# Four-layer graph network: the recurrence of the second layer runs in waves, with other layers' work in its ticks

## Chip, cores and metric
One core of a Trainium2 chip. The metric is the device time of one execution in microseconds, lower is better. Before the change three runs took 1012.2, 1012.52 and 1014.38 us; the median is 1012.52.

## The reference
64 graphs of 128 nodes with 128 features go through four layers, each added to its input after a layer norm and a ReLU. All tensors are fp32.

```
h = relu(layernorm(x)); x += L0(h)   # u = adj * exp(e_i + f_j); rows of u sum to 1; out = u @ (h W + b)
h = relu(layernorm(x)); x += L1(h)   # five steps of a GRU: m = h @ weight[l]; agg = (adj != 0)^T @ m; h = gru(agg, h)
h = relu(layernorm(x)); x += L2(h)   # d (adj + I) d @ h, times W^T, plus b, relu; d = rowsum^-0.5
h = relu(layernorm(x)); x += L3(h)   # 8 heads: softmax over leaky masked logits, values, projection, sigmoid
```

A GRU step is r = sigmoid(i_r + h_r), z = sigmoid(i_z + h_z), n = tanh(i_n + r * h_n), h = n + z * (h - n). Five steps follow each other for a graph; different graphs have nothing to do with each other in any layer.

## The kernel before
Four graphs make a group, so there are 16 groups, and a tile is 128 partitions by 512 columns (four graphs of 128). Everything stays in SBUF. Each engine has its own program; semaphores order them, and within an engine the order of the text is the order of execution. `sweep` (L50) writes such an order: it takes stages with offsets and goes through the groups, one after the other, so that a stage of offset 2 works two groups ahead.

The stretches come one after the other. First layer, for all 16 groups: normalise (`ln_stats` L420 and on, the power on GpSimd, `ln_apply` on ScalarE), transpose h and adjacency, project (`project`), exponentials (`exps`, L779), `aggregate`, `finish` (L537, small divisions and the new x). Then the second layer's first aggregation for all groups (`b_agg`). State and aggregate of every group lie in `hT_all` and `gT_all`.

Then the recurrence: step 0 of groups 0 to 15, step 1 of groups 0 to 15, and so on, 80 ticks. In a tick TensorE does 18 products of 512 columns (`gate_products`, L1069, through the helper `three`; each fp32 value is split in a high and a low part, three products each), then the aggregation of the tick two before (`c_agg`, L1108) and the four transposes of the new state of the tick before (`c_trans`, L1088). In the last step the aggregation falls away. VectorE casts and subtracts for the high and low part of h (`split_h`, L569), makes the candidate's input (`candidate`, L601, two operations), the new state (`new_state`, L590) and the low part of g (`low_g`). ScalarE has the two Sigmoids and the Tanh and copies out of PSUM: `keep_nat`, `keep_g`, `keep_h`, `high_g`. GpSimd computes (h - n) * z in two operations (`h_minus_n`).

Then the convolution for all groups (`d_trans`, `add_self` L628, `d_agg`, `d_project`, `scale_o`, `add_b2`, `relu_add`), and the third normalisation of three groups. After it keys and queries of group 0, ten DMAs that put their rows in place (`place_rows`, L301), and the attention: 128 units (a head of a group each), a tick per unit. The values of a group are made in eight chunks of 512 columns and kept by ScalarE (`keep_V`, L922), five ticks into the group before; two whole sets of values alternate.

ScalarE's functions need their table loaded. The compiler places the loads, and the trace has three: ahead of the first layer (which uses Exp), ahead of the first Sigmoid of the recurrence, and ahead of the first Exp of the attention.

## Time and profile before
| | us |
|---|---|
| median of the runs | 1012.52 |
| the profiled execution | 1015.05 |
| its span, first to last instruction | 1013.1 |
| TensorE busy | 918.2 (91%) |
| VectorE busy | 880.9 (87%) |
| ScalarE busy | 776.0 (77%) |
| GpSimd busy | 637.7 (63%) |

The names in rows: PE is TensorE's products, PEld its weight loads, DVE VectorE, ACT ScalarE, POOL GpSimd, SP the engine that issues DMAs. A row of a timeline gives the start, the duration, engine, line of the code, operation, what it writes and reads, how many such operations in a row are merged, and in brackets the idle time before it and what ended that. Products overlap each other in the pipe, so the distance of two starts says more than a duration. A product of fp32 data, not split, appears as two instructions: four graphs give eight.

### The profile page before, as it was taken

Reading aid. Unit: us, or ns where it says so; the run is one execution under the profiler, and the core shown is the slowest. Engines: PE = TensorE matmul, PEld = TensorE weight load, DVE = VectorE, ACT = ScalarE, POOL = GpSimd, SP = SyncE. Lnnn points to the kernel's source line nnn. Section 1 sums busy time; section 2 is a strip of 40 time slices with the busy share of each in tenths; the row PEclk is TensorE's granted clock in tenths of the full one; section 3 lists DMA queues with packets and bytes.
Section 4 is the critical chain, followed back from the end, with each engine's and each line's share of the span. In section 5 each row is a group of like instructions: output and inputs, shape, how many; then the busy total and the mean of one; then the engine's idle time right before and its main releaser. Section 6 shows DMA issues by size and latency. Waiting matters only on the chain.

```text
span 1013.1 us, 18718 instructions
## 1 busy us (share of the span) xinstructions
PE 918.2 (91%) x5433; PEld 771.8 (76%) x5433; DVE 880.9 (87%) x2781; ACT 776.0 (77%) x1581; POOL 637.7 (63%) x560
## 2 busy tenths in 40 slices
PE   4777789999999999999999968579999999999997
PEld 3666568888888888888888768468877778877886
DVE  4698879999999999999889999668888778888885
ACT  3699766776767667676776659778898999889996
POOL 2387534454545545454566647568888888888896
PEclk9799999999999999999999979889999999999999
DMA  6241000000000000000000022000000010000000
GB/s 198 63 129 30 1 1 1 1 1 1 1 1 1 1 1 2 1 1 1 1 1 22 1 67 81 23 25 24 25 26 26 25 44 27 25 25 26 26 25 22
DMA packets 48139, 25.36 MB, mean 25 GB/s; under 512 B 2852, under 2 KB 47607, under 8 KB 48039
## 3 DMA queue, kind: packets, MB, share of 16 engines
q1 hardware_dynamic: 46768, 23.44, 8.1%
q8 instruction: 45, 0.74, 0.3%
q10 hardware_dynamic: 1078, 0.53, 0.2%
q14 instruction: 56, 0.45, 0.1%
q0 software_dynamic: 192, 0.20, 0.1%
HBM read 18.92 MB, written 4.19 MB: 23 GB/s over the span
## 4 chain that ended last, share of the span: by engine, by line
PE 48%; POOL 23%; DVE 9%; ACT 8%; issue 8%; SPq 1%; DMA 1%; POOLq 0%; DVEq 0%; ACTq 0%
PE ps L1065 11%; PE ps L1067 11%; PE ps L1066 11%; POOL edges L396 11%; POOL gT_all L389 6%; PE ps L1118 6%; PE ps L1097 4%; POOL edges L389 4%; ACT work L744 3%; DVE bn L426 2%; PE ps L1187 1%; ACT hT_all L878 1%; ACT work L790 1%; DMA hT_all<-in_L_gnn_fc_w 1%; DVE mv L432 1%
## 5 line engine op out<-in xcount | busy, mean ns | idle before, releaser
L371 POOL TENSOR_TENSOR work<-hT_all,work 128x512 f32<-128x512 f32 x80 | 121.3, 1517 | 211.0 <-ACT work L835 211.0
L1065 PE MATMUL ps<-split,gru_w 128*128 128x512 f32 x480 | 198.0, 412 | 1.8 <-DVE split L580 1.8
L1067 PE MATMUL ps<-split,gru_w 128*128 128x512 f32 x480 | 190.4, 397 | 0.0
L1066 PE MATMUL ps<-split,gru_w 128*128 128x512 f32 x480 | 190.3, 397 | 0.0
L1187 PE MATMUL ps<-hT_all,edges 128*128 128x128 f32 x1024 | 141.2, 281 | 11.2 <-ACT edges L913 10.9
L1187 PEld LDWEIGHTS ps<-hT_all,edges 128*128 128x128 f32 x1024 | 125.4, 191 | 22.4 <-ACT edges L913 19.9
L396 POOL TENSOR_TENSOR edges<-edges,small 128x512 f32<-128x512 f32 x128 | 134.6, 1052 | 10.8 <-DVE small L665 10.8
L835 ACT ACTIVATE work<-work,gate_b 128x512 f32<-128x512 f32 x80 | 57.8, 723 | 103.5 <-DVE work L612 103.5
L580 DVE TENSOR_TENSOR split<-hT_all,split 128x512 fp32r<-128x512 f32 x80 | 120.1, 1501 | 7.7 <-ACT split L810 5.5
L660 DVE TENSOR_REDUCE small<-edges 128x4 f32<-128x512 f32 x128 | 86.9, 679 | 41.0 <-ACT edges L907 40.6
L349 POOL TENSOR_TENSOR rstd<-ve,half 128x4 f32<-128x4 f32 x64 | 66.3, 1036 | 81.3 <-DVE ve L436 60.7
L375 POOL TENSOR_TENSOR work<-work 128x512 f32<-128x512 f32 x80 | 112.1, 1401 | 6.3
L1067 PEld LDWEIGHTS ps<-split,gru_w 128*128 128x128 f32 x480 | 90.7, 189 | 22.4
L1065 PEld LDWEIGHTS ps<-split,gru_w 128*128 128x128 f32 x480 | 90.6, 189 | 20.8 <-DVE split L580 2.0
L1066 PEld LDWEIGHTS ps<-split,gru_w 128*128 128x128 f32 x480 | 91.0, 190 | 18.2
L578 DVE CAST split<-hT_all 128x512 fp32r<-128x512 f32 x64 | 94.0, 1469 | 0.1
L389 POOL TENSOR_TENSOR edges<-edges 128x512 f32<-128x512 f32 x64 | 66.7, 1042 | 42.5 <-ACT edges L901 41.9
L827 ACT ACTIVATE work<-ps,gate_b 128x512 f32<-128x512 f32 x80 | 55.2, 690 | 36.1 <-PE ps L1067 36.1
L1171 PE MATMUL ps<-ident,edges 128*128 128x128 f32 x512 | 78.3, 275 | 2.0 <-POOL edges L396 1.9
L1171 PEld LDWEIGHTS ps<-ident,edges 128*128 128x128 f32 x512 | 61.3, 140 | 24.5 <-POOL edges L396 12.4
L389 POOL TENSOR_TENSOR gT_all<-gT_all 128x512 f32<-128x512 f32 x64 | 71.1, 1110 | 12.9 <-ACT gT_all L901 10.4
L913 ACT ACTIVATE edges<-ps 128x512 f32<-128x512 f32 x128 | 75.5, 590 | 3.9 <-PE ps L1171 3.3
(168 smaller groups left out, 2336.1 us busy)
## 6 DMA issues: line engine op xcount, KB each, us to landing
gT_all<-in_adj SPq DMA_DIRECT2D x32, 256.0 KB, 2.9
x_all<-in_x SPq DMA_DIRECT2D x16, 256.0 KB, 3.3
work<-in_adj SPq DMA_DIRECT2D x16, 256.0 KB, 2.8
out_x<-x_all SPq DMA_DIRECT2D x16, 256.0 KB, 2.6
gru_w<-split SPq DMA_DIRECT2D x64, 4.0 KB
gru_w<-gru_w SPq DMA_DIRECT2D x64, 4.0 KB
hT_all<-in_L_gnn_fp_w ACTq DMA_DIRECT2D x1, 512.0 KB, 8.2
hT_all<-in_L_gnn_fc_w SPq DMA_DIRECT2D x1, 512.0 KB, 9.5
```

Of the source, the lines that this page charges most:

```text
L371: pool.tensor_tensor(flat(diff[:, b]), hT_all[:, g], flat(cand_n[:, b]), ALU.subtract).then_inc(c_d, 1)
L375: pool.tensor_tensor(diff[:, b], diff[:, b], gate_z[:, b], ALU.mult).then_inc(c_zd, 1)
L389: pool.tensor_tensor(X_of(u), X_of(u), along(max_of(u)), ALU.subtract).then_inc(u_Z, 1)
L396: pool.tensor_tensor(P_u[:, u % 4], E_u[:, u % 4], along(sm(h, 3)), ALU.mult).then_inc(u_P, 1)
L578: dve.tensor_copy(split[:, b, 0], hT_all[:, g]).then_inc(c_hhi, 1)
L580: dve.tensor_tensor(split[:, b, 1], hT_all[:, g], split[:, b, 0].bitcast(F32), ALU.subtract).then_inc(c_hsp, 1)
L660: dve.tensor_reduce(sm(u, 2), E_u[:, u % 4], AX.X, ALU.add).then_inc(u_s, 1)
L1065: pe.matmul(ps[:, bank], hi, split[:, b, src], start=start, stop=False)
L1066: pe.matmul(ps[:, bank], lo, split[:, b, src], start=False, stop=False)
L1067: return pe.matmul(ps[:, bank], hi, split[:, b, src + 1], start=False, stop=stop)
L1171: last = pe.transpose(ps[:, 2 + u % 2, j * P:(j + 1) * P], P_u[:, u % 4, j], ident[:, :])
L1187: last = pe.matmul(ps[:, 4 + b, j * P:(j + 1) * P], A_u[:, u % 4, j], V[:, b, j, h * P:(h + 1) * P], start=False, stop=(h == HEADS - 1), s ...
```

## The change
The recurrence runs in four waves of four groups (`WAVE`): five steps of groups 0 to 3, then of groups 4 to 7, and so on, still 80 ticks. A group's next step comes four ticks later instead of sixteen. The first layer and the first aggregation of groups 4 to 15 are placed in the ticks, one group in five ticks, stage by stage (`first_at`); so is the convolution of groups 0 to 10 (`conv_at`). Only groups 0 to 3 have their first layer before tick 0, and groups 11 to 15 their convolution from tick 77 on. Keys, queries and rows of group 0 are made in ticks 65 to 70, its values in ticks 80 to 83.

The new state is written in place (`h_of`), the high and low parts of h and g are kept per group in `splits` instead of being made ahead of each tick: the cast on VectorE becomes a copy on ScalarE (`high_h`), `keep_h` and `keep_g` fall away, `high_g` and `low_g` read PSUM. The pre-activation is written over the reset gate. First layer and convolution have one buffer for each of their tiles instead of two, and inside the ticks they share PSUM banks 6 and 7; `claim` makes each writer of a bank wait until the one before has been read. The copy of the transposed adjacency goes from ScalarE to VectorE. The second layer's first transposes and aggregation are one stage (`second_h`), followed by three copies on ScalarE and two subtractions on VectorE (`first_high`, `first_low`). In the attention values lie in half sets of four heads, three in rotation (`V_of`), and `VALUES_FROM` goes from 5 to 7. Loads of x and adjacency follow the ticks.

```diff
+WAVE = 4
+WAVE_TICKS = WAVE * STEPS
+C_TICKS = NG * STEPS
+FIRST_TICK = -11
+LATE = 11
+LAST_TICK = C_TICKS + 7
...
+def step_at(t):
+
+    if not 0 <= t < C_TICKS:
+        return None
+    wave, r = divmod(t, WAVE_TICKS)
+    step, i = divmod(r, WAVE)
+    return wave * WAVE + i, step
+
...
+def first_at(t, offset):
+
+    s = t - offset
+    if -9 <= s < WAVE - 9:
+        return s + 9
+    k = (s + 1) // 5 + WAVE
+    if s >= -1 and (s + 1) % 5 == 0 and k < NG:
+        return k
+    return None
+
...
+def conv_at(t, offset, late):
+
+    for k in range(NG):
+        if k < LATE:
+            at = WAVE_TICKS * (k // WAVE) + WAVE_TICKS + 2 + 5 * (k % WAVE) + offset
+        else:
+            at = C_TICKS - 3 + (k - LATE) + late
+        if at == t:
+            return k
+    return None
+
...
+        def V_of(g, j, half):
+
+            return V_sets[(2 * g + half) % 3][:, 4 * j:4 * j + 4]
...
+            return 5 - g % 2 if g else 6
...
+        def conv_banks(g):
+            return (6, 7, 6) if g < LATE else (2, 3, g % 2)
...
+            def low_h(t):
+
+                g, l = step_at(t)
+                if l == STEPS - 1:
+                    return
+                dve.wait_ge(c_hhi, kept(t))
+                dve.wait_ge(c_z, t + 1)
+                dve.tensor_tensor(h_lo(g), h_of(g), h_hi(g).bitcast(F32), ALU.subtract).then_inc(c_hlo, 1)
+            def low_g(t):
+
+                g, l = step_at(t)
+                if l == STEPS - 1:
+                    return
+                dve.wait_ge(c_ghi, kept(t))
+                dve.tensor_tensor(g_lo(g), ps[:, 5], g_hi(g).bitcast(F32), ALU.subtract).then_inc(c_glo, 1)
...
+            def first_low(g):
+
+                dve.wait_ge(b_hhi, g + 1)
+                dve.tensor_tensor(h_lo(g), ps[:, 6], h_hi(g).bitcast(F32), ALU.subtract).then_inc(b_hlo, 1)
+                dve.wait_ge(b_ghi, g + 1)
+                dve.tensor_tensor(g_lo(g), ps[:, 7], g_hi(g).bitcast(F32), ALU.subtract).then_inc(b_glo, 1)
...
+                if step_at(t - 3):
+                    low_g(t - 3)
+                k = first_at(t, 8)
+                if k is not None:
+                    first_low(k)
+                k = first_at(t, 2)
+                if k is not None:
+                    keep_adjT(k)
+                if step_at(t):
+                    candidate(t)
+                if step_at(t - 1):
+                    new_state(t - 1)
+                if step_at(t - 2):
+                    to_x(t - 2)
+                    low_h(t - 2)
+                k = conv_at(t, -2, 3)
+                if k is not None:
+                    add_self(k)
+                k = first_at(t, 5)
+                if k is not None:
+                    finish(k)
+                    ln_stats(ln_b, k, a_x1, k + 1)
+                k = conv_at(t, 0, 0)
+                if k is not None:
+                    ln_stats(ln_d, k, c_x2, k + 1)
+                k = first_at(t, -1)
+                if k is not None:
+                    ln_stats(ln_a, k, x_ld[k], 16)
...
+            def first_high(g):
+
+                act.wait_ge(b_T, g + 1)
+                act.activation(h_of(g), ps[:, 6], ACT.Copy).then_inc(b_hk, 1)
+                act.activation(h_hi(g), ps[:, 6], ACT.Copy).then_inc(b_hhi, 1)
+                act.wait_ge(b_g, g + 1)
+                act.activation(g_hi(g), ps[:, 7], ACT.Copy).then_inc(b_ghi, 1)
...
+                if step_at(t - 3):
+                    high_g(t - 3)
+                k = first_at(t, 8)
+                if k is not None:
+                    first_high(k)
+                k = first_at(t, 4)
+                if k is not None:
+                    exps(k)
+                k = first_at(t, 2)
+                if k is not None:
+                    keep_hT(k)
+                k = conv_at(t, 3, 3)
+                if k is not None:
+                    keep_HT(k)
+                if step_at(t - 2):
+                    keep_nat(t - 2)
+                if step_at(t):
+                    reset(t)
+                k = first_at(t, 7)
+                if k is not None:
+                    second_apply(k)
+                k = first_at(t, 1)
+                if k is not None:
+                    first_apply(k)
+                k = conv_at(t, 2, 2)
+                if k is not None:
+                    conv_apply(k)
+                if step_at(t):
+                    candidate_and_update(t)
+                k = conv_at(t, 4, 4)
+                if k is not None:
+                    scale_o(k)
+                if step_at(t - 1):
+                    high_h(t - 1)
+                k = heads_ln_at(t, 2)
+                if k is not None:
+                    heads_apply(k, range(GW))
+                if t == C_TICKS + 2:
...
+            def claim(bank, until, value):
+
+                if free[bank]:
+                    pe.wait_ge(*free[bank])
+                free[bank] = (until, value)
...
+                if step_at(t):
+                    gate_products(t)
+                k = conv_at(t, 4, 4)
+                if k is not None:
+                    conv_project(k)
+                if step_at(t - 2):
+                    state_aggregate(t - 2)
+                if step_at(t - 1):
+                    state_transposes(t - 1)
+                k = first_at(t, 7)
+                if k is not None:
+                    second_h(k)
+                k = first_at(t, 4)
+                if k is not None:
+                    aggregate(k)
+                k = first_at(t, 3)
+                if k is not None:
+                    project(k)
+                k = first_at(t, 1)
+                if k is not None:
+                    adj_transposes(k)
+                    h_transposes(k)
+                k = conv_at(t, -3, 3)
+                if k is not None:
+                    conv_transposes(k)
+                k = conv_at(t, 2, 3)
+                if k is not None:
+                    conv_aggregate(k)
+                if t == 65:
+                    transpose_he(0)
+                if t == 67:
+                    keys_and_queries(0)
+                if C_TICKS <= t < C_TICKS + 4:
+                    for c in range(2):
+                        values(0, 2 * (t - C_TICKS) + c)
+
+            for t in UNIT_TICKS:
                 g, h = divmod(t, HEADS)
                 if 0 <= t < UNITS:
                     logits(t)
-                if h == 3 and 0 <= g + 1 < NG:
+                if h == 3 and 0 <= g < NG - 1:
                     keys_and_queries(g + 1)
                 if 0 <= t - 5 < UNITS:
...
```

## Rows read from the trace of the kernel before
**Rows 1.** stretches of the span: busy us of each engine, granted clock, DMA
```profile
32.70:139.60 106.90, 77.18 (x577) 68.41 (x577) 90.16 (x470) 96.22 (x266) 65.41 (x61) 0.96 0.18 53
139.60:581.10 441.50, 441.37 (x2261) 364.03 (x2262) 424.93 (x517) 302.41 (x525) 231.91 (x159) 1.00 0.01 2
581.10:662.00 80.90, 53.34 (x353) 48.68 (x351) 64.46 (x254) 59.21 (x164) 44.61 (x37) 0.83 0.19 54
662.00:1013.10 351.10, 330.99 (x2156) 278.08 (x2156) 286.19 (x1472) 308.43 (x607) 288.38 (x284) 0.99 0.10 27
```

**Rows 2.** timeline of PE in an ordinary tick: start, us, engine, line, operation
```profile
303.53 1.05 PE L1118 MATMUL ps<-edges,work 128*128 128x128 f32 x8
304.55 0.66 PE L1097 MATMUL ps<-ident,work 128*128 128x128 f32 x4
304.96 0.48 PE L1065 MATMUL ps<-split,gru_w 128*128 128x512 f32 x1
310.69 0.48 PE L1065 MATMUL ps<-split,gru_w 128*128 128x512 f32 x1
```

**Rows 3.** the same timeline in a last-step tick
```profile
553.52 0.48 PE L1065 MATMUL ps<-split,gru_w 128*128 128x512 f32 x1
557.82 0.60 PE L1097 MATMUL ps<-ident,work 128*128 128x128 f32 x4
558.17 0.48 PE L1065 MATMUL ps<-split,gru_w 128*128 128x512 f32 x1
```

**Rows 4.** waits from 200 to 500 us: total us, times, longest
```profile
PEld ps L1097 <- DVE work L599: 8.1, 50, 0.2
```

**Rows 5.** timeline of ACT in the first layer
```profile
41.47 0.28 ACT L783 ACTIVATE gT_all<-ps,c 128x4 f32<-128x4 f32 x1
42.96 1.64 ACT L744 ACTIVATE work<-x_all,nmr,rstd 128x128 f32<-128x128 f32 x4
```

**Rows 6.** timeline of PE in the first layer
```profile
42.21 1.06 PE L1044 MATMUL ps<-work 128*128 128x130 f32 x8
43.10 1.06 PE L1034 MATMUL ps<-W0e,work 128*128 128x130 f32 x8
```

**Rows 7.** timeline of DVE in the last-step tick
```profile
555.97 0.75 DVE L608 SCALAR_TENSOR_TENSOR work<-ps,gate_b,work 128x512 f32<-128x512 f32 x1 [0.28 <-ACT work L827]
...
557.36 0.68 DVE L599 TENSOR_TENSOR work<-work 128x512 f32<-128x512 f32 x1
```

**Rows 8.** timeline of ACT around its two table loads
```profile
138.03 1.28 ACT L827 ACT_TABLE_LOAD   x1
142.07 0.69 ACT L827 ACTIVATE work<-ps,gate_b 128x512 f32<-128x512 f32 x1 [2.76 <-PE ps L1067]
...
666.65 1.28 ACT L907 ACT_TABLE_LOAD   x1
667.95 0.63 ACT L907 ACTIVATE edges<-edges 128x512 f32<-128x512 f32 x1
```

**Rows 9.** timeline of DVE, operations with two SBUF inputs
```profile
300.85 1.67 DVE L580 TENSOR_TENSOR split<-hT_all,split 128x512 fp32r<-128x512 f32 x1
...
643.94 1.23 DVE L451 SCALAR_TENSOR_TENSOR nmr<-mv,rstd 128x4 f32<-128x4 f32 x1 [0.91 <-POOL rstd L349]
```

**Rows 10.** timeline of POOL, the same times and one alone
```profile
300.61 1.36 POOL L375 TENSOR_TENSOR work<-work 128x512 f32<-128x512 f32 x1
...
583.43 1.27 POOL L375 TENSOR_TENSOR work<-work 128x512 f32<-128x512 f32 x1
```

**Rows 11.** timeline of DVE: `finish` and statistics
```profile
43.30 0.16 DVE L542 COPY small<-ps 128x4 f32<-128x4 f32 x1 [2.91 <-PE ps L1044]
...
44.17 1.12 DVE L554 SCALAR_TENSOR_TENSOR x_all<-ps,small,work 128x128 f32<-128x128 f32 x4
...
45.62 0.86 DVE L426 BATCH_NORM_STATS2 bn<-x_all 128x6 f32<-128x128 f32 x4
```

**Rows 12.** timeline of PE, first logits
```profile
662.01 0.79 PE L1164 MATMUL ps<-split,gru_w 128*128 128x512 f32 x1 [5.81 <-DMA gru_w<-gru_w]
```

More of the change, by code:

```diff
@@ L22 @@
 LOW = 32
[L23 removed]
+VALUES_FROM = 7
 KQ = LOW + HEADS
@@ L711, in _ @@
+            for t in UNIT_TICKS:
                 g, h = divmod(t, HEADS)
@@ L893, in _ @@
[L893 to L895 removed]
+                    last.then_inc(ln_e.s_h, 1)
             def leaky(u):
@@ L1009, in _ @@
             pe.wait_ge(a_ycol, 1)
-            def transposes(g, b, layer=0):
-                t = g + NG * layer
-                pe.wait_ge(ln_h, t + 1)
-                back(pe, a_hT, t)
-                for j in range(GW):
-                    last = pe.transpose(ps[:, 0, j * P:(j + 1) * P], h_s[:, b, j], ident[:, :])
-                last.then_inc(a_T, 1)
-            def adj_transposes(g, q, _):
-                pe.wait_ge(a_ld[q], (g - q) * 4 + 16)
-                back(pe, a_adjT, g)
-                for j in range(GW):
-                    last = pe.transpose(ps[:, 1, j * P:(j + 1) * P], adj4[:, q, j], ident[:, :])
-                last.then_inc(a_Ta, 1)
@@ L1030, in project, with h_transposes @@
+            def h_transposes(g):
+                pe.wait_ge(ln_a.s_h, g + 1)
+                bank = h_bank(g)
+                claim(bank, a_hT, g + 1)
+                for j in range(GW):
+                    last = pe.transpose(ps[:, bank, j * P:(j + 1) * P], a_h[:, j], ident[:, :])
+                last.then_inc(a_T, 1)
+            def project(g):
                 pe.wait_ge(a_hT, g + 1)
-                back(pe, a_Y, g - 1)
+                bank = proj_bank(g)
+                claim(bank, a_Y, g + 1)
+                claim(bank + 1, a_Y, g + 1)
@@ L1042, in aggregate, with second_h @@
                 for j in range(GW):
                     o = (j % 2) * 256
-                    last = pe.matmul(ps[:, 4 + j // 2, o:o + P + 2], adjT_s[:, b, j], Y_s[b][:, j], start=True, stop=True)
+                    last = pe.matmul(ps[:, bank + j // 2, o:o + P + 2], a_adjTs(g)[:, j], a_Ys[:, j], start=True, stop=True)
                 last.then_inc(a_agg, 1)
-            def b_agg(g, b, _):
+            def second_h(g):
+                pe.wait_ge(ln_b.s_h, g + 1)
+                claim(6, b_hlo, g + 1)
+                for j in range(GW):
+                    last = pe.transpose(ps[:, 6, j * P:(j + 1) * P], a_h[:, j], ident[:, :])
+                last.then_inc(b_T, 1)
@@ L1117, in c_agg, with conv_transposes @@
                 for j in range(GW):
-                    last = pe.matmul(ps[:, 6 + b, j * P:(j + 1) * P], new_h[:, b, j], edges[:, g, j], start=True, stop=True)
+                    last = pe.matmul(ps[:, 5, j * P:(j + 1) * P], new_h[:, t % 2, j], edges_of(g)[:, j], start=True, stop=True)
                 last.then_inc(c_g, 1)
-            def d_trans(g, b, _):
-                pe.wait_ge(d_ld[b], (g - b) * 8 + 16)
-                back(pe, d_adjT, g - 1)
-                if isinstance(g, int) and g == 0:
-                    pe.wait_ge(c_gk, NG * (STEPS - 1))
+            def conv_transposes(g):
+                pe.wait_ge(d_ld, g * 16 + 16)
+                bank = conv_banks(g)[0]
+                claim(bank, d_adjT, g + 1)
```

976 lines of the change are left out of this document (510 added, 466 removed).

## Prediction
> **What bounds the kernel now.** I read the stretches first, then one tick of the recurrence on every engine, then the waits. The stretches [rows 1] cut the span of 1013.1 us at the first transpose of the first layer (32.7), the first gate product (139.6), the end of the last gate product (581.1) and the first logits (662.0): 106.9 us of first layer and first aggregation, 441.5 us of recurrence, 80.9 us of convolution with the hand-over to attention, 351.1 us of attention. In the recurrence TensorE is busy for 441.4 of 441.5 us and VectorE for 424.9; in the 106.9 us stretch TensorE is busy for 77, in the 80.9 us one for 53. So two stretches wait on chains between engines and the long one has no gap on TensorE.
>
> Busy can hide a wait, so I look at starts. A tick (one group, one step) lasts 5.73 us: 304.96 to 310.69 [rows 2]. In a last step, where the aggregation is missing, it is 4.65 us: 4.30 for 18 gate products, then 0.35 for four transposes [rows 3]. The aggregation and what follows it takes 303.53 to 304.55, 1.02 us, of which 0.16 (8.1 us over 50 ticks) is a wait for VectorE's new state [rows 2, 4]. TensorE's own work per tick is thus 5.57 us with aggregation and 4.65 without. The recurrence is bound by TensorE, with VectorE a hair behind.
>
> **The terms of the sum.** The profile's span is the base; its execution took 1015.05 us, 1.95 above the span, and the median of the runs is 1012.52, 2.5 below that execution. I carry the difference in span over to the median.
>
> Term 1, up to the first gate product. Only groups 0 to 3 come before it. Their first layer goes through single buffers, so exponentials, aggregation and next projection follow each other: 1.5 us (41.47 to 42.96), 0.9 and 0.9 (42.21 to 43.10 for eight) and about 0.5 of hand-overs (estimate) [rows 5, 6]: 3.8 per group. The first transposes start at 32.7 [rows 1]; four normalisations of 1.6 us [rows 5] and the copies between them put the first exponentials at 39.9, the fourth at 51.4, their end at 52.9. Then normalisation, products, three copies, normalisation, products (1.6 + 1.4 + 1.6 + 1.6 + 1.4 with hand-overs 0.5) end at 61. Gate 0 starts at 61 instead of 139.6: -78.6. Bounds: 57 (the old pitch of 4 us with half the ramp) and 70 (a full ramp on every engine).
>
> Term 2, the 80 ticks as TensorE's work: 64 x 5.57 + 16 x 4.65 = 430.9. Added in them: 12 groups of first layer, each three sets of four transposes (3 x 0.45) and three of eight products (3 x 0.9), 4.2 with change-overs, 50.4; 11 convolutions of 0.45 + 0.9 + 0.9 + 0.1 = 2.35, 25.9; the second aggregations of groups 2 and 3, the first head transposes and key products, 4; clock at its lower level at the start, as it is behind 139.6 now, 2. Sum 513. The ramp of the first four ticks adds 4.
>
> What leaves costs TensorE nothing: the cast on VectorE (replaced by a copy on ScalarE) and two copies per tick on ScalarE. They free VectorE, whose ticks now take 3.2 us (low part of g, two candidate operations, new state, low part of h, about 0.6 to 0.77 each [rows 7]) plus, per five ticks, 7.5 us for a first-layer group (statistics 1.6 twice, `finish` 2.0, three passes over a PSUM bank 1.8, edges and shifts 0.5) and 3.1 us for a convolution (1.6, two passes 1.3, shift 0.2). That is 26.6 us against TensorE's 5 x 5.57 + 4.2 + 2.35 = 34.4: VectorE isn't the bound by its sum. What counts is where its work falls. In TensorE's queue the transposes of state t-1 stand behind the gates and the aggregation of tick t; on VectorE the new state t-1 stands behind candidate t. Without delay it is ready 4.55 us after the start of the tick (553.52 to 557.36 + 0.7 [rows 3, 7]); TensorE wants it at 5.2, and at 4.3 where there is no aggregation. Every delay of the candidate over 0.65 us goes to TensorE whole.
>
> Term 3a, the function tables. Each Sigmoid now follows an Exp of another group twelve times, and back. A load takes 1.28 us and comes at once behind the operation ahead of it, not at the wait (138.03, ahead of a wait of 2.8 us) [rows 8]. The order on ScalarE in such a tick is: high part, load, exponentials, state copy, load, reset gate. The update gate and a high part of the tick before end 0.9 us before the tick begins, the high part of this one 0.4 before; load to +0.9, exponentials to 2.4, copy 2.9, load 4.2. The reset gate starts at 4.2 instead of 1.7, the new state is ready at 7.05, TensorE stands for 1.85. Bounds: 0 if VectorE had the candidate late anyway, 2.6 (two loads) plus 0.9 in ticks without aggregation. Value 1.85, 12 times: 22.
>
> At the switch before attention the operation it is for starts 0.02 us behind the load [rows 8]: 1.3 us a switch. The Trainium skill, page ScalarE: Activation LUTs, section What ACT_TABLE_LOAD costs, adds a drain and gives about 2.66 us for every switch of set, and its section Rules for kernel authors asks to finish one set before the next, which speaks against this change; by that figure this term would be 33 us more.
>
> Term 3b, the lag of VectorE. In three of five ticks it has 6 to 8 us of work. What makes it worse: while GpSimd runs a 128x512 operation, a VectorE operation of two SBUF inputs stands still. The one started at 300.85 took 1.67 us, GpSimd's ran until 301.97; a 128x4 one at 643.94 took 1.23; alone they take 0.68 and about 0.16 (as the 128x4 copy at 43.30) [rows 7, 9 to 11]. GpSimd's two operations of a tick (2 x 1.27, alone [rows 10]) start when the low part of h ends and cover just the chain of small operations in `finish`. In the tick with `finish` and the statistics of the second layer: VectorE enters 1.9 late from the statistics of the tick before, candidate from 2.9, low part until 5.5, `finish` 2.0 (43.30 to 45.29 [rows 11]) plus 1.7 in two stops, statistics 1.6 (0.86 for their first part), so 11.0 us against a tick of 6.9. VectorE begins the next tick 4.1 us late, the new state comes at 6.9 (TensorE wants 5.2: 1.7), and the transposes of the adjacency wait for `add_self` behind it (0.8). 2.5 us, 12 times: 30. Bounds: 0.3 (no stop: VectorE is 1.75 late and the candidate, which starts at 2.45, absorbs it) and 5.5 (each small operation stopped for a whole GpSimd operation).
>
> Term 3c: 16 ticks whose transposes come 0.25 us before the state is ready, 4.5; the lag falling on such ticks, 4.5; the ticks with convolution alone, 1.5. Sum of the recurrence: 513 + 4 + 22 + 30 + 10.5 = 579.5, +138 against 441.5.
>
> Term 4, from the last gate to the first logits. Five convolutions remain (11 to 15). The last state needs tanh, two GpSimd operations, the sum: 3.7 us; then per tick projection 1.0, transposes 0.5, `add_self` 0.8 with hand-over, aggregation 1.1, two value chunks 1.4: 4.8 us, four times, one of 3.3, then projection, scaling, bias, relu 4.5, and 1 more before: 30. Keys, queries, their rows and values of group 0 are ready by then; today the logits wait 5.8 us for them [rows 12] at the end of a chain inside the 80.9. That is 51 us less. Bounds 23 (ScalarE's own work of 22) and 38.
>
> Term 5, attention: the same units. Without value chunks in the first seven ticks -3; half sets give each chunk at least a tick more than its reader needs. 348. Bounds 343 and 355.
>
> Sum: 61 + 579.5 + 30 + 348 = 1018.5, against 1013.1: +5, thus some 1017 us as median. TensorE's work alone would have made it 64 us faster; the stalls eat that.
>
> **Rivals.**
> A, not slower: the lag is absorbed (0.3 instead of 2.5 in term 3b) and only the table loads cost. Against it: the stops are in the trace; for it: VectorE has 26.6 us of work in 34.4. Time: 1017 - 26 = 991, down to 978 with the lower bounds of terms 4 and 3c.
> B, slower by much: VectorE's stops push the cycle of five ticks to VectorE's length: 26.6 + nine stops of 1.27 = 38, plus table tick 1.85 and restart 2.5, 42.4 instead of 34.4 + 4.35 = 38.8. 12 x 3.6 = 43 at worst, half of it likely: 1039. It decides from 1 us per cycle up.
> C: a switch in mid-stream also loses the overlap of the operations around it, 0.6 us each, since ScalarE must be empty for it. 24 x 0.6 = 14 on the path of the reset gate: 1031. The rows of the two loads, with nothing lost beside them, speak against. The figure of the Trainium skill's page ScalarE: Activation LUTs would put this case at 1050.
>
> **Numbers.** Forecast (1008 to 1026) 0.40, A 0.33, B 0.22, C 0.05. This measurement can tell about 0.2%, 2 us, from nothing. Faster by that (below 1010.5): A and a sixth of the forecast, 0.40; within: 0.11; slower: 0.49. The range leaves a tenth at each side: 982 to 1044; the likeliest case alone is 1008 to 1026.
>
> **What would show it.** First gate product near 61 us and last one near 640; 24 or so table loads more, the reset gate behind each pair 2.5 us later than in the tick before, and a wait of about 1.9 us of TensorE's state transposes on VectorE's `new_state` there; a second wait of 2 to 2.5 us two ticks on, with VectorE without idle time ahead of it; small operations in `finish` of over 1 us; logits some 30 us behind the last gate. Waits under 15 us in sum on TensorE in the recurrence would prove A, no idle time on VectorE there B. It is wrong if the recurrence stretch isn't 560 to 600 us.

## The result and the profile after

The changed kernel takes 1109.67 us (median of 4 runs, 1107.2 to 1111.95), the kernel before 1013.45 in the same comparison: a ratio of 1.094, 95% interval 1.091 to 1.097. The forecast was 1017, its range 982 to 1044. The direction was given its larger chance, the size was missed by 93 us.

The stretches of the profiled execution after the change, cut like [rows 1]: at 32.70, the first gate product, the end of the last one and the first logits. (The first transposes of the first layer start at 34.77 here; before they started at 32.78.) Columns: stretch and length, busy us of PE, PEld, DVE, ACT, POOL, granted clock as a share of full speed (1.00 is 2.4 GHz, 0.50 is 1.2 GHz), DMA share, GB/s.

```profile
32.70:70.50 37.80, 23.87 (x121) 21.09 (x121) 22.75 (x106) 18.27 (x53) 13.29 (x12) 0.68 0.00 1
70.50:701.70 631.20, 547.89 (x2950) 463.62 (x2948) 447.70 (x1013) 414.94 (x801) 304.32 (x233) 0.94 0.05 16
701.70:751.90 50.20, 27.92 (x138) 23.46 (x137) 16.20 (x67) 18.86 (x51) 10.61 (x10) 0.76 0.08 21
751.90:1110.20 358.30, 328.30 (x2144) 276.07 (x2141) 287.98 (x1474) 310.13 (x609) 291.50 (x287) 0.98 0.10 26
```

Against the sum of the forecast (61 + 579.5 + 30 + 348 = 1018.5): 70.5, 631.2, 50.2 and 358.3, so +9.5, +51.7, +20.2 and +10.3, together 91.7. The first thing to see is that all four stretches are late. The second is the TensorE column of the long one: busy for 547.9 of 631.2 us, where before it was busy for 441.4 of 441.5 [rows 1]. The third is its clock, 0.94 where it was 1.00.

Who holds TensorE there is in the view of waits, from 70 to 702 us. Columns: the waiting engine and line, who releases it, us in total, times, longest.

```profile
PE ps L1337 <- DVE x_all L693: 26.4, 9, 3.3
PE ps L1316 <- DVE h_state L727: 23.1, 16, 2.1
PE ps L1316 <- DVE x_all L748: 21.5, 13, 3.3
PE ps L1327 <- DVE splits L720: 5.3, 5, 1.3
PE ps L1228 <- DVE splits L700: 4.8, 1, 4.8
```

The forecast has the second row (state transposes waiting for `new_state`, 22 us for the table loads). The first is `conv_transposes` waiting for `finish`, the third the last state's transposes waiting for `to_x`; neither stands in it at that size. The last, 4.8 in tick 0, is the ramp, for which the forecast had 4. How the first comes about, in the tick that starts at 304.42 (TensorE, then VectorE, then GpSimd):

```profile
309.60 0.60 PE L1316 MATMUL ps<-ident,h_state 128*128 128x128 f32 x4
313.46 1.08 PE L1337 MATMUL ps<-ident,conv 128*128 128x128 f32 x4 [3.26 <-DVE x_all L693]
314.34 1.91 PE L1347 MATMUL ps<-conv 128*128 128x128 f32 x8
...
309.83 0.98 DVE L685 TENSOR_TENSOR a_small<-a_small,ef 128x4 f32<-128x4 f32 x1
310.85 0.18 DVE L687 RECIPROCAL a_small<-a_small 128x4 f32<-128x4 f32 x1
311.06 1.09 DVE L689 TENSOR_TENSOR a_small<-a_small,ef 128x4 f32<-128x4 f32 x1
312.19 1.13 DVE L693 SCALAR_TENSOR_TENSOR x_all<-ps,a_small,first 128x128 f32<-128x128 f32 x4
...
309.30 1.50 POOL L487 TENSOR_TENSOR gates<-h_state,gates 128x512 f32<-128x512 f32 x1 [2.02 <-ACT gates L1021]
310.87 1.26 POOL L490 TENSOR_TENSOR gates<-gates 128x512 f32<-128x512 f32 x1
```

TensorE has nothing left but the adjacency of the convolution, whose bank 6 still holds the first layer's aggregate. `finish` reads that bank, and stands at the end of VectorE's tick. Two of `finish`'s operations on 128x4 elements (L685, L689) last 0.98 and 1.09 us and end at 310.81 and 312.15, when GpSimd's two large ones end (310.80, 312.13); the reciprocal between them, with one input, takes 0.18; in [rows 11] a copy of this size takes 0.16, in [rows 9] a stopped one 1.23. Then look at L1347: eight products in 1.9 us, where eight of this kind before take 1.05 [rows 2]. TensorE stood for 3.26 us ahead of them and comes back at the lower clock: 0.50 is granted from 313.2 to 316.4.

The forecast's wait at the table loads, in the tick that starts at 337.3 (ScalarE, then TensorE):

```profile
337.13 1.28 ACT L963 ACT_TABLE_LOAD   x1
338.42 0.27 ACT L963 ACTIVATE ef<-ps,c 128x4 f32<-128x4 f32 x1
...
340.53 1.28 ACT L1014 ACT_TABLE_LOAD   x1
341.82 0.69 ACT L1014 ACTIVATE gates<-ps,gate_b 128x512 f32<-128x512 f32 x1
...
344.67 0.66 PE L1316 MATMUL ps<-ident,h_state 128*128 128x128 f32 x4 [2.06 <-DVE h_state L727]
```

The reset gate starts 4.5 us into the tick and TensorE stands for 2.06, where 4.2 and 1.85 were forecast. There are twelve such ticks (3, 8, 13 and so on to 58); nine of them show this wait. As in [rows 8] each function follows its load at once.

Behind the last gate TensorE's products of the values wait for ScalarE's copies of the values before:

```profile
720.80 0.77 PE L1409 MATMUL ps<-G,splits 128*128 128x512 f32 x1 [3.82 <-ACT h_state L1083]
733.54 0.77 PE L1409 MATMUL ps<-G,splits 128*128 128x512 f32 x1 [5.34 <-ACT h_state L1083]
743.55 0.77 PE L1409 MATMUL ps<-G,splits 128*128 128x512 f32 x1 [3.82 <-ACT edges L1083]
```

### The profile page after: what moved, and what is told of

Read it like the earlier page. It is cut to its first block, busy times and chain, and to the rows that moved or that the text cites. A ratio compares the mean times of both kernels' runs of the same rounds, so it can differ in the third digit from the quotient of the medians.

```text
span 1110.2 us, 18457 instructions
## 1 busy us (share of the span) xinstructions
PE 945.8 (85%) x5433; PEld 798.3 (72%) x5433; DVE 788.3 (71%) x2716; ACT 770.3 (69%) x1525; POOL 627.2 (56%) x560
## 4 chain that ended last, share of the span: by engine, by line
PE 32%; POOL 20%; DVE 19%; issue 11%; ACT 10%; POOLq 0%; DVEq 0%; ACTq 0%
POOL gates L533 10%; PE ps L1280 6%; PE ps L1281 6%; PE ps L1282 6%; POOL conv L526 5%; POOL first L526 4%; DVE gates L735 3%; DVE h_state L727 3%; PE ps L1316 2%; PE ps L1347 2%; PE ps L1327 2%; ACT L1014 1%; ACT L963 1%; DVE x_all L748 1%; DVE x_all L693 1%
## 5 line engine op out<-in xcount | busy, mean ns | idle before, releaser
L487 POOL TENSOR_TENSOR gates<-h_state,gates 128x512 f32<-128x512 f32 x80 | 116.6, 1457 | 282.2 <-ACT gates L1021 282.2
L1280 PE MATMUL ps<-splits,gru_w 128*128 128x512 f32 x480 | 205.0, 427 | 0.0
L1281 PE MATMUL ps<-splits,gru_w 128*128 128x512 f32 x480 | 195.2, 407 | 0.0
L1282 PE MATMUL ps<-splits,gru_w 128*128 128x512 f32 x480 | 194.3, 405 | 0.0
L735 DVE SCALAR_TENSOR_TENSOR gates<-ps,gate_b,gates 128x512 f32<-128x512 f32 x80 | 59.8, 747 | 115.5 <-ACT gates L1014 91.0
L533 POOL TENSOR_TENSOR gates<-h_state,small 128x512 f32<-128x512 f32 x128 | 134.4, 1051 | 10.9 <-DVE small L781 10.9
L776 DVE TENSOR_REDUCE small<-h_state 128x4 f32<-128x512 f32 x128 | 86.8, 678 | 43.1 <-ACT h_state L1064 42.7
L1021 ACT ACTIVATE gates<-gates,gate_b 128x512 f32<-128x512 f32 x80 | 57.8, 722 | 81.0 <-DVE gates L738 79.8
L1282 PEld LDWEIGHTS ps<-splits,gru_w 128*128 128x128 f32 x480 | 94.0, 196 | 23.5
L1280 PEld LDWEIGHTS ps<-splits,gru_w 128*128 128x128 f32 x480 | 95.4, 199 | 19.1
L1281 PEld LDWEIGHTS ps<-splits,gru_w 128*128 128x128 f32 x480 | 95.2, 198 | 19.4
L490 POOL TENSOR_TENSOR gates<-gates 128x512 f32<-128x512 f32 x80 | 104.6, 1307 | 6.3
L526 POOL TENSOR_TENSOR first<-first 128x512 f32<-128x512 f32 x64 | 66.6, 1040 | 28.5 <-ACT first L1058 27.9
L1377 PE MATMUL ps<-ident,gates 128*128 128x128 f32 x512 | 79.1, 277 | 1.3 <-POOL gates L533 1.3
L526 POOL TENSOR_TENSOR conv<-conv 128x512 f32<-128x512 f32 x64 | 71.0, 1110 | 15.8 <-ACT conv L1058 14.1
L1327 PE MATMUL ps<-edges,gates 128*128 128x128 f32 x512 | 67.8, 275 | 5.3 <-DVE splits L720 5.3
```

The source lines that it names most:

```text
L487: pool.tensor_tensor(flat(diff[:, b]), h_of(g), flat(cand_n[:, b]), ALU.subtract).then_inc(c_d, 1)
L490: pool.tensor_tensor(diff[:, b], diff[:, b], gate_z[:, b], ALU.mult).then_inc(c_zd, 1)
L526: pool.tensor_tensor(X_of(u), X_of(u), along(max_of(u)), ALU.subtract).then_inc(u_Z, 1)
L533: pool.tensor_tensor(P_u[u % 4], E_u[u % 4], along(sm(h, 3)), ALU.mult).then_inc(u_P, 1)
L735: dve.scalar_tensor_tensor(tt, ps[:, 1], gate_b[:, 3:4], tt, ALU.add, ALU.mult).then_inc(c_t1, 1)
L776: dve.tensor_reduce(sm(u, 2), E_u[u % 4], AX.X, ALU.add).then_inc(u_s, 1)
```

## The experiments

Three theories are told apart. Theory W: the waits that TensorE shows in the recurrence are the loss, and each costs once more through the clock behind it. Theory P: part of them comes from VectorE's small operations being held by GpSimd. Rival V: VectorE and its order set the pace, and a wait taken away comes back at the next instruction. For every run I cut the recurrence from the first gate product to the transposes behind the last one. The views of waits and stretches then split it into waiting and busy time of TensorE, the wait ahead of those last transposes included; the work is the same in all rows but for what the clock makes of it. All kernels but the first and the last were timed once, and the changed kernel's own runs lie 4.75 us apart.

| kernel | one run, us | recurrence | TensorE waits | TensorE busy | granted clock |
|---|---|---|---|---|---|
| changed kernel | 1109.67 (median) | 632.5 | 84.0 | 547.9 | 0.94 |
| e1_sigmoid | 1074.39 | 594.9 | 59.7 | 534.7 | 0.96 |
| e2_exps_later | 1090.32 | 611.2 | 66.4 | 544.2 | 0.94 |
| e3_two_banks | 1105.46 | 627.2 | 75.4 | 550.3 | 0.94 |
| e4_conv_later | 1078.92 | 601.6 | 67.1 | 533.8 | 0.97 |
| e8_finish_only | 1068.37 | 588.2 | 58.4 | 529.0 | 0.98 |
| e12_psum_operand | 1090.43 | 610.8 | 71.7 | 538.5 | 0.96 |
| e5_three_moves | 1050.18 | 570.7 | 42.8 | 526.7 | 0.99 |
| e6_short_finish | 1019.04 | 539.3 | 19.9 | 518.3 | 0.99 |
| e10_all_moves | 999.57 (median) | 532.9 | 16.3 | 515.5 | 1.00 |

**e1_sigmoid** computes the first layer's exponentials as sigmoids, so no table has to be changed for them. Its results are not those of the reference; only its time is of use.

```diff
-                act.activation(ef[...], fe[:, :, :, P], ACT.Exp, bias=c0[:, 0:1])
+                act.activation(ef[...], fe[:, :, :, P], ACT.Sigmoid, bias=c0[:, 0:1])
-                act.activation(a_Ys[:, :, P]..., fe[:, :, :, P + 1], ACT.Exp,
+                act.activation(a_Ys[:, :, P]..., fe[:, :, :, P + 1], ACT.Sigmoid,
```

> The two exponentials of the first layer are computed as Sigmoid, for which ScalarE has its table in place: the 12 pairs of table loads in the recurrence (and four pairs ahead of it) are gone, the values of the first layer are others. Theory W (the waits that TensorE shows are the price): the 12 ticks with a load lose the 2.06 us wait for the new state, so 25 us, and what the lower clock after each wait costs, some 5 to 10 more: 1110 becomes 1075 to 1085. Rival V (VectorE and the order of its work set the pace, the waits only show where TensorE meets it): the same wait stands again at the next instruction, and the time falls by less than 8 us.

1074.4 us, 35 less, just past theory W's range. The waits fall by 24.3 us and the busy time by 13.2 more: the ticks with a pair of loads (3, 8, 13, ... of the 80), last steps aside, go from 8.7 to 9.9 us down to 6.43.

**e2_exps_later** keeps the loads and moves them.

```diff
                 k = first_at(t, 4)
-                if k is not None:
+                if k is not None and k < WAVE:
                     exps(k)
...
                 if step_at(t):
                     reset(t)
+                k = first_at(t, 4)
+                if k is not None and k >= WAVE:
+                    exps(k)
```

> ScalarE's exponentials of the later groups stand behind the reset gate's sigmoid of their tick instead of ahead of it; all 12 pairs of loads are still made. Theory W: the reset gate comes on time (about 1.9 us after the tick's start instead of 4.2), tanh comes later by some 4 us but has slack up to the next tick, and the time falls by nearly as much as in e1_sigmoid: 15 to 30 us. Rival V: under 8 us. Rival L (a load costs where it stands): tanh and the update are late instead, the wait for the new state stands in the next tick, no gain or a loss.

1090.3 us, 19 less, inside theory W's range. ScalarE in a tick with both loads, behind the reset gate that starts at 327.48:

```profile
328.18 1.28 ACT L963 ACT_TABLE_LOAD   x1
...
330.95 0.74 ACT L1021 ACTIVATE gates<-gates,gate_b 128x512 f32<-128x512 f32 x1
331.71 1.28 ACT L1024 ACT_TABLE_LOAD   x1
333.00 0.69 ACT L1024 ACTIVATE gates<-ps,gate_b 128x512 f32<-128x512 f32 x1
```

Tanh (L1021) takes no load behind either function, so the second load moves on to the update gate's sigmoid. The wait for the new state falls to 7.2 us over 16 times, and the table ticks are 6.43 us here too. It gains less than e1_sigmoid: the wait for `finish`'s bank grew to 29.2, the tick that holds it took 12.5 us in most cycles instead of 11.5, and TensorE's busy time fell by 3.7 us only.

**e3_two_banks** gives the last state's transposes a second bank.

```diff
-                    last = dve.scalar_tensor_tensor(x_all[:, g, j], ps[:, 4, j * P:(j + 1) * P], maskT[:, o:o + 1],
+                    last = dve.scalar_tensor_tensor(x_all[:, g, j], ps[:, 4 + t % 2, j * P:(j + 1) * P], maskT[:, o:o + 1],
...
+                bank = 4 + t % 2 if l == STEPS - 1 else 4
...
-                    claim(4, c_x2, g + 1)
...
+                    claim(bank, c_x2, g + 1)
...
```

> The transposes of a group's last state take banks 4 and 5 in turn instead of bank 4 alone. Theory W: the 13 waits for the reader of bank 4 (21.5 us in the recurrence, 25.8 in all) go, and the clock drop behind them (gates of such a tick last up to 7.75 us instead of 4.3, three times): 25 to 38 us less, 1072 to 1085. Rival V: VectorE is as late as before and the next instruction (the product or the gate of the next tick) waits instead: under 8 us.

1105.5 us, 4 less: rival V was right here, and 4 us is no more than two runs of one kernel differ by; the recurrence is 5.3 us shorter. The waits for `to_x` are gone (22.7 us with the one ahead of the last transposes), but the one for `new_state` rose from 23.1 to 30.7, the waits behind it grew by 6.5, and the busy time by 2.4. One last-step tick, in the changed kernel and in this one:

```profile
218.47 1.09 PE L1316 MATMUL ps<-ident,h_state 128*128 128x128 f32 x4 [3.30 <-DVE x_all L748]
```

```profile
214.63 0.95 PE L1317 MATMUL ps<-ident,h_state 128*128 128x128 f32 x4 [2.16 <-DVE h_state L727]
```

Of the 3.30 us the bank had only 1.14; the state itself was 2.16 late, because each wave's first last-step tick (18, 38, 58) is a table tick. Only what comes last shows in a wait.

**e4_conv_later** takes the convolution out of the bank's way.

```diff
                 if step_at(t):
                     gate_products(t)
+                k = conv_at(t, 3, 1000)
+                if k is not None:
+                    conv_aggregate(k)
+                k = conv_at(t, -2, 1000)
+                if k is not None:
+                    conv_transposes(k)
...
-                k = conv_at(t, -3, 3)
+                k = conv_at(t, -1000, 3)
                 if k is not None:
                     conv_transposes(k)
-                k = conv_at(t, 2, 3)
+                k = conv_at(t, -1000, 3)
                 if k is not None:
                     conv_aggregate(k)
```

(`conv_at(t, 3, 1000)` holds for the first 11 groups alone, `conv_at(t, -1000, 3)` for the others; ScalarE's `keep_HT` moves behind `candidate_and_update` with it.)

> TensorE's adjacency transposes and aggregation of the convolution for the first 11 groups stand behind the gates of the next tick instead of at the end of their own, with ScalarE's copy behind that tick's update. Theory W: the 9 waits for the first layer's banks (26.4 us, up to 3.3 each) go, and the slow products behind them (eight of 1.57 to 1.91 us instead of 0.9): 26 to 40 us less, 1070 to 1084. Rival V: VectorE's finish of the first layer makes the next tick late just the same, since the candidate stands behind it: under 10 us.

1078.9 us, 31 less, by theory W. The 26.4 us wait is gone, but the waits for `new_state` and `to_x` grew by 6.2 and the one for `add_self`'s adjacency by 3.4: net 16.9, and 14.1 of busy time.

**e8_finish_only** shortens `finish` and moves nothing. The factor exp of a row's own term stands above and below the fraction line of its attention weights, so it cancels; the reciprocal is taken of the sum itself, and the copy of the sum falls away too.

```diff
-                dve.tensor_copy(den, agg[:, :, :, P])
...
-                dve.tensor_tensor(a_small[:, 1], a_small[:, 0], ef[:, g % 2], ALU.mult).then_inc(a_s1, 1)
...
-                dve.reciprocal(a_small[:, 2], a_small[:, 1]).then_inc(a_s2, 1)
...
-                dve.tensor_tensor(a_small[:, 3], a_small[:, 2], ef[:, g % 2], ALU.mult).then_inc(a_s3, 1)
+                dve.reciprocal(rden, agg[:, :, :, P]).then_inc(a_s3, 1)
```

> The changed kernel with VectorE's finish shortened alone (no operation was moved). Theory P: the first layer's banks come free 2.2 us earlier in 9 ticks, and VectorE is in time for the tick behind them in the others: 20 to 35 us less than 1110, of which the clock is some. Rival: in the changed kernel the wait for the bank is set by where finish stands in VectorE's tick (behind the candidate, the new state and the low halves, 5 us), and its own length is a part only: under 15 us.

1068.4 us, 41 less, more than any other single edit and than theory P's range. The waits of the same view as above:

```profile
PE ps L1310 <- DVE x_all L742: 21.5, 13, 3.3
PE ps L1310 <- DVE h_state L721: 20.7, 13, 2.1
PE ps L1331 <- DVE x_all L687: 7.6, 9, 0.9
```

The first row of the changed kernel, 26.4, is 7.6 now, so 2.1 us less in each of 9 ticks; the ticks behind `finish` in cycles without convolution (5, 10, 15) go from 8.96 to 6.59. Two held products per five ticks, with the copy and the hand-overs beside them, were worth 26 us of waits and 19 of busy time. The wait for `to_x` (21.5) did not move, and 7.6 us of the wait for the bank are left without any stop.

**e12_psum_operand** asks whether it was their count or their operands.

```diff
-                dve.tensor_tensor(a_small[:, 1], a_small[:, 0], ef[:, g % 2], ALU.mult).then_inc(a_s1, 1)
+                dve.tensor_tensor(a_small[:, 1]..., agg[:, :, :, P], ef[:, g % 2]..., ALU.mult).then_inc(a_s1, 1)
```

> The changed kernel with one operand moved: the first of finish's two small products reads the sum from PSUM, where it lies, instead of its copy in SBUF (the copy and all other operations stay). Theory P (a VectorE operation with two SBUF inputs is held while GpSimd works on two SBUF tiles; one with an input in PSUM is not): this product falls from 1.0 us to 0.2 in each of the 12 ticks, the second product comes up to 0.8 earlier and is held until the same GpSimd operation ends, or slips in ahead of the next: 12 x 0.8 to 12 x 2 and some clock, 8 to 30 us less than 1110. Rival: small operations at this place take a microsecond for another reason (the wait for the result ahead, a queue): both products stay at 1.0 to 1.1 and the time within 3 us.

1090.4 us, 19 less. VectorE and GpSimd in the tick that answers to the one shown first:

```profile
299.51 0.16 DVE L685 TENSOR_TENSOR a_small<-ps,ef 128x4 f32<-128x4 f32 x1
299.71 0.18 DVE L688 RECIPROCAL a_small<-a_small 128x4 f32<-128x4 f32 x1
299.92 0.56 DVE L690 TENSOR_TENSOR a_small<-a_small,ef 128x4 f32<-128x4 f32 x1
...
298.97 1.50 POOL L487 TENSOR_TENSOR gates<-h_state,gates 128x512 f32<-128x512 f32 x1 [3.50 <-ACT gates L1022]
300.55 1.26 POOL L490 TENSOR_TENSOR gates<-gates 128x512 f32<-128x512 f32 x1
```

The product with an input in PSUM takes 0.16 us in the middle of L487, and so it does each of the nine times that it falls into a GpSimd operation; in the changed kernel it was held in each of those nine. The other one (L690), with both in SBUF, ends at 300.48 as L487 ends at 300.47. For this product the place of one operand decides, as theory P says. The Trainium skill, page SBUF — State Buffer, section SBUF: two separate sides, calls the pair of ports that VectorE and GpSimd share an exclusive lock for a whole instruction and names VectorE operations with two SBUF inputs against GpSimd operations that read SBUF; both rows agree with it. Theory P's two inputs are not the whole of it, though. This is from the changed kernel, in the tick shown first:

```profile
305.02 1.16 DVE L571 TENSOR_SCALAR ln_a_ve<-ln_a_mv 128x4 f32<-128x4 f32 x1
304.87 1.29 POOL L490 TENSOR_TENSOR gates<-gates 128x512 f32<-128x512 f32 x1
```

A TENSOR_SCALAR of the statistics has one input, in SBUF, and ends with GpSimd's operation all the same, while the reciprocal, with one input in SBUF too, takes 0.18 us beside L487 above. These stops of the statistics were in every kernel of the table; no run took them away.

**e5_three_moves** joins e2, e3 and e4; **e6_short_finish** adds e8's edit.

> The moves of e2_exps_later, e3_two_banks and e4_conv_later together. If their gains (19, 4 and 31 us) only add up: 1055. If the two banks pay only once the other two lags are gone (in e3_two_banks the wait for bank 4 came back as a wait for the new state, which the late reset gate of the same ticks had set): 1035 to 1045. If VectorE's work is the floor then: 1060 or more, with waits for VectorE's new state and products in most ticks.

> As e5_three_moves, and VectorE's finish of the first layer without its two small products of two SBUF tiles (the factor exp of the row's own term stands above and below the fraction line of the attention weights and cancels; the reciprocal is taken of the sum itself). Theory P (a small operation of two SBUF inputs is held while GpSimd runs a large one: about 1.0 us instead of 0.2, rows of before and after): finish becomes 2.2 us shorter, VectorE is in time for the tick behind it, and the time falls by 12 x 0.8 to 12 x 2, 10 to 20 us, against e5_three_moves. Rival: TensorE has its own work by then and the finish was covered: under 4 us.

e5 takes 1050.2 us: 59 less, where the three gains add to 54. So at most 5 us came from the second bank being in company, where 10 to 20 were thought possible. `finish` still makes the tick behind it 10.3 us long. e6 takes 1019.0, 31 less than e5 and more than expected: that tick falls to 7.95, from 42.8 us of waits 19.9 are left, and TensorE is busy for 518 of 539 us.

**e7_tail** turns to what stands behind the last gate: `keep_V` at the start of ScalarE's tick, `values` between `conv_transposes` and `conv_aggregate`, group 4's first transposes in banks 4 and 5, the constant rows in two ticks. ScalarE also no longer computes the exponential of a row's own term, which the short `finish` does not read. **e10_all_moves** adds two moves, of `relu_add` behind `add_self` and of the first `mask_values` ahead of the tail.

> As e6_short_finish, and: behind the last gate, ScalarE's copies of the values stand at the start of a tick and TensorE's products of the values between a group's adjacency transposes and its aggregation; group 4's first two transposes take banks 4 and 5; the constant rows are made in two ticks. From the trace of e6_short_finish: 13 us of waits for the copies of the values, behind the last gate, and the clock that falls behind each (products at 0.43 us instead of 0.23): 12 to 22 us less; tick 0 loses its wait of 4.75 us for the bank; the tick with the constant rows is 10.1 us long where its work is 8, 2 us. Sum 18 to 28: 991 to 1001, below the kernel before. Rival: the convolution's own chain (transposes, vector, products, copy, products, scale) is what takes 10 us a group there, and the tail falls by under 6: 1005 to 1012.

> As e7_tail, and behind the last gate: VectorE adds a group's convolution to x behind the next group's adjacency instead of ahead of it, and GpSimd masks the first values two ticks behind the last step instead of behind its whole tail. In the trace of e7_tail VectorE waited 1.96, 1.95, 6.58 us for GpSimd's add ahead of add_self, and TensorE 0.5, (3.1 in part) and 3.63 us behind it; the second logits waited 2.7 us for the mask. Theory W: 6 to 10 us less: 993 to 997, ratio to before 0.982 to 0.986. Rival: ScalarE's copies are the next limit of a tail tick (5.5 us of work each) and under 3 us is won.

e7 takes 1003.0 us, 16 less than e6 and short of the 18 expected: the tail is 41.1 us instead of 51.3, tick 0 is 8.3 instead of 12.45, and the constant rows give nothing (the tick they were in falls from 10.1 to 8.4, the three behind it grow by 2.2 together). The exponential left out shows as 0.16 us in the tick behind each pair of table loads (6.12 to 5.96), 2 us in all. e10 takes 999.57 (median of 6 runs, 997.98 to 1002.49), ratio to before 0.987, interval 0.985 to 0.990; 3 less than e7, where 6 to 10 were expected. Its stretches, the third from the last state's transposes on:

```profile
32.70:71.40 38.70, 24.58 (x121) 22.20 (x121) 21.14 (x95) 17.62 (x49) 13.28 (x12) 0.69 0.00 1
71.40:604.30 532.90, 515.53 (x2950) 437.22 (x2948) 419.71 (x975) 410.13 (x789) 303.25 (x233) 1.00 0.06 18
604.30:639.50 35.20, 22.44 (x137) 18.74 (x137) 16.19 (x66) 19.61 (x51) 11.00 (x11) 0.95 0.13 38
639.50:997.20 357.70, 328.38 (x2141) 275.40 (x2141) 288.56 (x1474) 309.16 (x607) 290.51 (x286) 0.98 0.09 25
```

The tail gave its 6 us (35.2 against 41.1); the first gate product, with the same code ahead of it in both, came 2.8 later.

**e11_all_but_exps** is e10 with the exponentials back where the change has them.

> As e10_all_moves, but ScalarE's exponentials stand ahead of the reset gate, as in the changed kernel. Theory W: a tick with the pair of loads is 8.7 us long instead of 6.43, 12 times, so 24 to 30 us more than e10_all_moves. Rival: with VectorE relieved of the finish's two held products the delay is absorbed in the next tick: under 12 us more.

1016.7 us, 17 more, between both cases; the recurrence is 556.3 instead of 532.9, 23.4 longer, near theory W's 24, and the tail 1.5. The start, which again has the same code in both kernels, was 7.2 us shorter. The first stretch of e11:

```profile
32.70:64.15 31.45, 19.90 (x117) 17.32 (x116) 19.01 (x84) 17.64 (x49) 13.27 (x12) 0.80 0.00 1
```

Against the 38.70 us of e10 at a clock of 0.69: 7.2 us, between executions of one and the same code, of which TensorE's busy time is 4.7. Some 2.8 us of it arose before the first layer began: its first transposes start at 31.81 here and at 34.62 in e10.

**e9_before_finish** puts the short `finish` into the kernel before.

> The kernel before with the same shorter finish. There the first layer stands ahead of the recurrence, and no small operation of it stands in a tick. If finish is on no path there, within 2 us of before. If the first layer is set by VectorE, 16 groups x 0.4 to 2 us: 6 to 30 us less.

1006.7 us against 1012.0 of the kernel before beside it, 5 less, between the two cases. The first gate product comes at 133.5 instead of 139.6 us, so the gain stands where `finish` does; but it is one run, and the start varies by as much. Of the 13 us that e10 wins against the kernel before, some 7 would be left against this one, by single runs; that wasn't settled.

## Why the prediction was wrong

Three steps failed: the clock behind the waits of the recurrence, put at nothing beyond 2 us at the start, was 32.4; the last steps (term 3c), with 4.5 us for the late state and 4.5 for the lag, had 22.7 us of waits for a reader of bank 4; and in term 4 the chunks of values were priced as products without a wait, where they stood for 13.0 us.

*Term 1*, first gate at 61: 70.5. Two of the 9.5 us were lost before the first transposes (34.77 instead of 32.78). The steps came in the order named, but they were priced at full clock: at 0.68 eight projections take up to 1.94 us, not 0.9. The same start gave 64.15 in e11 and 71.4 in e10, so the upper bound of 70 was short too, and 61 was not reached even at 0.80.

*Term 2*, 513 us of TensorE work: right. e10 is busy for 515.5. The changed kernel's 547.9 is the same work with a clock of 0.94 in place of 1.00.

*Term 3a*, table loads, 22 us: right as a wait. It is 2.06 in nine ticks; in the other three, last steps, the state is 2.16 late, hidden by the wait for bank 4 until e3; together 25. Not priced was the clock behind it: e1 gave 13.2 us of busy time beside its 24.3 of waits. "What leaves costs TensorE nothing" held.

*Term 3b*, VectorE's lag, 30 us: the stops stand (0.98 and 1.09 where 1.7 was added), the path was wrong, and that the size is near is luck. By the difference of e8 the stops caused 25.2 us of waits: 18.8 at the first layer's bank, 4.0 ahead of the state's aggregation, 2.4 for the new state. I had them reach TensorE twelve times in the tick after `finish`, through the state and `add_self`. They do so in three cycles (ticks 5, 10, 15: 0.76 and 1.32 each). In the nine with a convolution they reach it in the same tick, since `conv_transposes` claims a bank that `finish` must free; and 7.6 us of that wait stay without the stops. I had listed what stands behind which instruction on each engine's queue, and had not listed who owns each PSUM bank.

*Term 3c*, last steps, "transposes come 0.25 us before the state is ready", 4.5 us (16 times 0.25 is 4.0): failed. They wait for a reader, not only for the state: all use bank 4, and `to_x`, which frees it, stands on VectorE behind `new_state` of the next group. 22.7 us. e3 shows that the bank alone is worth only 5 of the recurrence; in table ticks the late state stands right behind it. It takes the moves of e2 and e4 (e5) and the short `finish` (e6) beside it to bring the waits down.

The clock had one line, 2 us at the start. It took 32.4 us in the recurrence (547.9 less 515.5), the largest single miss. The recurrence's +51.7 is, within a microsecond, TensorE's busy time (547.9 against the 513 of the sum, 34.9) and its waits (84.0 against 66.5, 17.5).

*Term 4*, 30 us behind the last gate: 50.2. The terms named add to 31.7, not 30. The step "then per tick ... two value chunks 1.4" left out that a chunk waits for the copy of the chunk before, which ScalarE made a tick later behind a convolution's scaling. Three waits of 3.8 to 5.3 us, 13.0 of the 22.3 us that TensorE stood there, and products at the lower clock behind each; another 4.4 are waits of the last two groups' transposes for `to_x`. The moves of e7 took ten us from this stretch, those of e10 six more, to 35.2.

*Term 5*, attention 348: 358.3. By the starts of every eighth logits a group takes 22.24 us in the middle, 22.05 before; twelve such are 2.3 us. The first eight take 21.1 instead of 16.9, since the logits now start while the last two convolutions are scaled; before they started late [rows 12] but free. The last eight take 16.0 instead of 14.5. This was read and not tested; e10 has it still (357.7).

*Rivals.* A, the lag absorbed: fell, the waits are 84 us where under 15 would have shown it, and taking the stops away gave 19 to 41 us. B, VectorE as the bound: fell by its own sign, VectorE is busy 448 of 631 us and, by its group in the page of the changed kernel (busy, mean ns of one, idle just before and for whom), stood 115.5 us ahead of the candidate, 91.0 of them for the reset gate:

```profile
L735 DVE SCALAR_TENSOR_TENSOR gates<-ps,gate_b,gates 128x512 f32<-128x512 f32 x80 | 59.8, 747 | 115.5 <-ACT gates L1014 91.0
```

Its order decided, not its sum.

C, overlap lost at a switch: fell, in e2 the second load starts 0.02 us behind tanh and the sigmoid 0.01 behind it. By the Trainium skill, page ScalarE: Activation LUTs, section What ACT_TABLE_LOAD costs, a drain as long again would stand between them; no row here has it. Its section Rules for kernel authors, to finish one set before the next, was sound advice for this kernel all the same: placed ahead of the reset gate the switches cost 35 us, and placed behind it some of that is still paid.

## What to carry to other kernels

When work of another stage is laid into a loop, go through the shared PSUM banks as you go through queues: for each claim, who frees it, and what stands ahead of that reader on its engine. Price every wait of TensorE twice, once as time and once as slow products behind it; here the second price was 0.2 to 0.8 of the first in five of the six single edits (e3's busy time rose by 2.4 us), and 32 us beside 68 of waits from the changed kernel to e10. And a wait names only what came last: remove it alone and the next one may stand right behind it, as with the two banks, so take a view of starts for the second-latest input before an edit is priced.

## What the runs showed of the hardware

- A VectorE operation of 128x4 elements with both inputs in SBUF takes 0.98 to 1.09 us while GpSimd works on 128x512 tiles, and ends with GpSimd's operation; with one input in PSUM it takes 0.16. A TENSOR_SCALAR of this size with its one input in SBUF is held too (1.16), a reciprocal is not (0.18). The forecast had the stop for two inputs; what a single operand's place is worth (19 us here) it had not.
- After a stop of 3.3 us TensorE's eight 128x128 products take 1.91 us instead of 1.05 (granted clock 0.50 from 313.2 to 316.4), and the first gate product behind them comes 0.57 ahead of the next (315.91 to 316.48) where it is 0.31 in e6 (67.49 to 67.80).
- The start of the kernel, the same code, took between 31.5 us (e11, granted clock 0.80) and 38.7 (e10, 0.69) from 32.70 to the first gate product. The mean clock does not order the starts: in e7, with this code too, it was 0.56 and the stretch 35.9 us. What sets the difference was not found. Differences of under 7 us between single runs of such kernels are read from the stretch that an edit touches, not from the total.
- A table load of 1.28 us begins as soon as the function ahead of it ends and is followed at once; tanh needed no load on either side of the switch.
